# Weight loads and splits moved in three stages of a four-layer graph network

### Which function is being tuned?

```python
# layer 0: softmax aggregation over edges, then two dense layers
z = relu(batchnorm((agg + x) @ W1 + b1)) @ W2 + b2             # 768 -> 1536 -> 768
x = layernorm(x + (x + z))
# layer 1: two graph attentions (4 heads of 512, then 1 head of 768)
x = layernorm(x + gat(elu(gat(x, W1)), W2))
# layer 2: norm, two attentions (4 heads of 192, 2 heads of 96), join
xn = layer_norm(x) * g + b
out2 = gat(gat(xn, W1), W2)
x = layernorm(x + concat([x, out2]) @ Wu + bu)                 # 960 -> 768
# layer 3: two attentions (8 heads of 128, 1 head of 768), weights given as W.T
x = layernorm(x + gat(relu(gat(x, W1.T)), W2.T))
# gat: h = x @ W; e = leaky_relu(s_src[src] + s_dst[dst]); softmax per dst; sum over edges
```

### Which lines change?

In the first layer, the four first row tiles alternate between two sets of banks, and a transposition waits for the split before the last one; the weights' copies and splits all follow the four rows; the two small batch-norm rows move to GpSimd's queue, on which the bias and the reloaded rows now wait for the twelfth weight split, and the first two attention vectors for the rows of tiles 4 and 5. In the second place, three instead of two weight blocks are taken a unit, through a ring of three. In the third, the eight join blocks are split in units 0, 2, 4, 6, 10, 10, 11 and 11 instead of 0 to 7, the raw rows of the next projection lie in buffers of their own and are loaded from unit 5 on, and `invert` and `finish` of a unit stand one unit later, between `upper` and `greatest`. The start of the turned weights, FIRST_F, is 8 both before and after.

```diff
             def __init__(self, ctx, name, banks, K, F, S, heads=0, relu=False, bias_row=None, natural=0, turned=0,
-                         w_in=None, w_in_xt=False):
+                         w_in_xt=False):
                 self.name, self.banks, self.K, self.F, self.S, self.heads, self.relu = name, banks, K, F, S, heads, relu
...
                     if w_in_xt:
-                        w_in = self.xt_hi[:].rearrange("p r k n -> p (r k n)").bitcast(F32)
-                        w_in = w_in.rearrange("p (r k) -> p r k", r=turned)
-                    self.w_in = sb(ctx, f"{name}_w_in", [P, turned, K], F32) if w_in is None else w_in
+                        self.w_raw = [xt[:].rearrange("p r k n -> p (r k n)").bitcast(F32)
+                                      for xt in (self.xt_hi, self.xt_lo)[:turned]]
+                    else:
+                        w_in = sb(ctx, f"{name}_w_in", [P, turned, K], F32)
+                        self.w_raw = [w_in[:, r] for r in range(turned)]
                     self.w_loaded = [sem(f"{name}_w_loaded{r}") for r in range(turned)]
...
                     sp.wait_ge(self.a_summed, f - self.turned_ring + 1)
-                sp.dma_start(self.w_in[:, f % self.turned_ring], w_d[f * P:(f + 1) * P, :]
+                sp.dma_start(self.w_raw[f % self.turned_ring], w_d[f * P:(f + 1) * P, :]
                              ).then_inc(self.w_loaded[f % self.turned_ring], 16)
...
                     into = ps[:, at:at + self.S].rearrange("p (e h) -> p e h", e=2)[:, :, h]
-                    mm = pe.matmul(into, self.w_in[:, f % self.turned_ring, k * P:(k + 1) * P], self.att_t[:, :, f],
+                    mm = pe.matmul(into, self.w_raw[f % self.turned_ring][:, k * P:(k + 1) * P], self.att_t[:, :, f],
                                    start=(f == 0 and k == 0), stop=(f == self.FT - 1), skip_group_check=True)
...
                         at = (OUT_X + b) * BANK + (k - ka) * P
-                        mm = pe.transpose(ps[:, at:at + P], self.w_in[:, r, k * P:(k + 1) * P], ident[:])
+                        mm = pe.transpose(ps[:, at:at + P], self.w_raw[r][:, k * P:(k + 1) * P], ident[:])
                     mm.then_inc(self.w_turned, 1)
...
 
+
+                def turn_bank(n):
+                    return DOWN if n < CH[0][1] and n % 2 else TURN
+
                 def turn_beside_up(c, f):
...
                     def _(sp):
-                        for k in range(2):
-                            sp.dma_start(bn_rows[k * FT:(k + 1) * FT], bn_d[k].rearrange("(a b) -> a b", b=P)
-                                         ).then_inc(bn_in, 16)
                         for m in range(MW):
...
 
+                        for k in range(2):
+                            pool.dma_start(bn_rows[k * FT:(k + 1) * FT], bn_d[k].rearrange("(a b) -> a b", b=P)
+                                           ).then_inc(bn_in, 16)
+                        pool.wait_ge(w_split, 2 * KT)
                         pool.dma_start(b2, over_partitions(ins["L0_gnn_b2"])).then_inc(b2_in, 16)
...
                             load_again(i)
-                        load_att(0)
-                        load_att(1)
                         for i in range(T):
...
                             load_again(i + ROWS)
+                            if i in CH[1]:
+                                load_att(CH[1].index(i))
                         load_att(2)
...
                             n = order[way, i]
-                            if n:
-                                pe.wait_ge(turn_free, n)
+                            ahead = 1 if n < CH[0][1] else 0
+                            if n > ahead:
+                                pe.wait_ge(turn_free, n - ahead)
                             if way == "out":
...
                             for k in range(KT):
-                                at = TURN * BANK + k * P
+                                at = turn_bank(n) * BANK + k * P
                                 mm = pe.transpose(ps[:, at:at + P], of[:, k * P:(k + 1) * P], ident[:])
...
                         pe.wait_ge(bn_in, 32)
-                        pe.transpose(bank(DOWN, 2 * FT), bn_rows[:], ident[0:2 * FT, 0:2 * FT]).then_inc(bn_turned, 1)
+                        pe.transpose(bank(DOWN + 2, 2 * FT), bn_rows[:], ident[0:2 * FT, 0:2 * FT]).then_inc(bn_turned, 1)
                         for c, (t0, t1) in enumerate(CH):
...
                                 act.activation(xt[:, i, 0, a:z_].rearrange("p k n -> p (k n)"),
-                                               ps[:, TURN * BANK + a * P:TURN * BANK + z_ * P], ACT.Copy
+                                               ps[:, turn_bank(n) * BANK + a * P:turn_bank(n) * BANK + z_ * P], ACT.Copy
                                                ).then_inc(high, 1)
...
                             take("in", i)
-                            weights_high(i)
-                        for m in range(CH[0][1], KT):
+                        for m in range(KT):
                             weights_high(m)
...
                                 ins_ = v.tensor_tensor(xt[:, i, 1, a:z_].rearrange("p k n -> p (k n)"),
-                                                       ps[:, TURN * BANK + a * P:TURN * BANK + z_ * P],
+                                                       ps[:, turn_bank(n) * BANK + a * P:
+                                                          turn_bank(n) * BANK + z_ * P],
                                                        xt[:, i, 0, a:z_].rearrange("p k n -> p (k n)"), ALU.subtract)
...
                             split("in", i)
-                            weights_low(i)
                         v.wait_ge(bn_turned, 1)
-                        v.tensor_copy(bn[:].rearrange("p e f -> p (e f)"), bank(DOWN, 2 * FT)).then_inc(bn_saved, 1)
-                        for m in range(CH[0][1], KT):
+                        v.tensor_copy(bn[:].rearrange("p e f -> p (e f)"), bank(DOWN + 2, 2 * FT)).then_inc(bn_saved, 1)
+                        for m in range(KT):
                             weights_low(m)
...
                 banks = Banks("g5")
-                lin = Projection(ctx, "l2a", banks, D, H2 * C2, 2 * H2, heads=H2, natural=2)
+                lin = Projection(ctx, "l2a", banks, D, H2 * C2, 2 * H2, heads=H2, natural=3)
                 norm = RowNorm(ctx, "n1", x)
...
                         att.load_logc(sp, 0)
-                        for k in range(2):
+                        for k in range(3):
                             lin.sp_weights(sp, ins["L2_gnn_W1"], k)
...
                         for u in range(T):
-                            for k in range(2 * u + 2, min(2 * u + 4, lin.KT)):
+                            for k in range(3 * u + 3, min(3 * u + 6, lin.KT)):
                                 lin.sp_weights(sp, ins["L2_gnn_W1"], k)
...
                             att.highs(act, u + 1)
-                            for k in range(2 * u, min(2 * u + 2, lin.KT)):
+                            for k in range(3 * u, min(3 * u + 3, lin.KT)):
                                 lin.act_weights(act, k)
...
                             affine(u - 1)
-                            for k in range(2 * u, min(2 * u + 2, lin.KT)):
+                            for k in range(3 * u, min(3 * u + 3, lin.KT)):
                                 lin.v_weights(v, k)
-                            if 2 * u + 2 == lin.KT:
+                            if 3 * u + 3 == lin.KT:
                                 lin.v_score_weights(v)
...
                 join = Projection(ctx, "l2c", banks, K, D, 0, bias_row=ins["L2_gnn_bu"], natural=2)
-                lin = Projection(ctx, "l3a", banks, D, H4 * C4, 2 * H4, heads=H4, turned=2, w_in=join.w_in)
+                lin = Projection(ctx, "l3a", banks, D, H4 * C4, 2 * H4, heads=H4, turned=2, w_in_xt=True)
                 norm = RowNorm(ctx, "n3", x)
...
                 ROW, last = K % P, join.KT - 1
-                FIRST_F = join.KT
+                FIRST_F = LAST_HEAD - 2
+                JOIN_AT = [0, 2, 4, 6, LAST_HEAD, LAST_HEAD, LAST_HEAD + 1, LAST_HEAD + 1]
+                assert join.KT == len(JOIN_AT)
+
+                def join_now(s):
+                    return [k for k in range(join.KT) if JOIN_AT[k] == s]
 
...
                             att.load_unit(sp, u)
-                            if 2 + u < join.KT:
-                                join.sp_weights(sp, ins["L2_gnn_Wu"], 2 + u)
-                            if u == FIRST_F - 1:
-                                sp.wait_ge(join.w_split, join.KT)
+                            for k in range(2, join.KT):
+                                if JOIN_AT[k - 2] == u - 1:
+                                    join.sp_weights(sp, ins["L2_gnn_Wu"], k)
+                            if u == FIRST_F - 3:
                                 for f in range(2):
...
                             att.highs(act, s + 1)
-                            if s < join.KT:
```

(13 more changed lines are left out.)

### What does the profiler show before the change?

How to read it: one execution, slowest core, us unless ns; L and a number is a source line. 1 busy time by engine, 2 the same in 40 slices (tenths; PEclk the granted TensorE clock), 3 DMA queues, 4 the chain that set the end, 5 groups by cost and what they waited for, 6 DMA issues and landing times. The chain is left out here.

```text
span 2563.4 us, 38005 instructions
## 1 busy us (share of the span) xinstructions
PE 2345.4 (91%) x14696; PEld 1567.4 (61%) x14696; DVE 1661.5 (65%) x3280; ACT 993.8 (39%) x1799; POOL 42.0 (2%) x87
## 2 busy tenths in 40 slices
PE   5599969999998999999779989978899899999988
PEld 2244435755445555555446589968665599997655
DVE  7777535435447777778686577656443479995377
ACT  2433343332114333333222156545332357774231
POOL 0000000000000000000000000000000000000000
PEclk8799979999999999999889999988899899999989
DMA  2011143101003222130320055225000356661031
GB/s 85 34 52 44 65 139 130 38 28 60 17 36 109 85 87 97 52 107 32 123 99 11 1 204 189 99 89 195 31 1 1 121 185 227 220 216 59 13 116 43
DMA packets 59909, 226.83 MB, mean 88 GB/s; under 512 B 7303, under 2 KB 9867, under 8 KB 59610
## 3 DMA queue, kind: packets, MB, share of 16 engines
q1 hardware_dynamic: 55306, 204.08, 22.5%
q0 software_dynamic: 4432, 20.39, 2.4%
HBM read 202.72 MB, written 21.72 MB: 88 GB/s over the span
## 5 line engine op out<-in xcount | busy, mean ns | idle before, releaser
L1506 PE MATMUL ps<-feat,t3a_pt_hi 128*128 128x128 f32 x1600 | 195.6, 278 | 0.0
L1506 PEld LDWEIGHTS ps<-feat,t3a_pt_hi 128*128 128x128 f32 x1600 | 189.2, 195 | 0.0
L1508 PE MATMUL ps<-slots,t1a_pt_hi 128*128 128x512 f16 x400 | 152.1, 380 | 0.0
L1509 PE MATMUL ps<-slots,t1a_pt_hi 128*128 128x512 f16 x400 | 152.1, 380 | 0.0
L1510 PE MATMUL ps<-slots,t1a_pt_lo 128*128 128x512 f16 x400 | 152.0, 380 | 0.0
L418 PE MATMUL ps<-sm_hi,count_t 128*128 128x512 f16 x300 | 115.5, 385 | 30.8 <-DVE sm_lo L305 28.7
L1506 PE MATMUL ps<-feat,t2a_pt_hi 128*128 128x192 f32 x800 | 137.4, 327 | 0.0
L1548 ACT ACTIVATE t3a_pt_hi<-ps 128x512 f32<-128x512 f32 (+1 forms) x240 | 109.2, 527 | 61.3 <-PE ps L1487 60.6
L391 PE MATMUL ps<-hot_src,hot_dst 128*128 128x512 f16 (+1 forms) x612 | 123.9, 354 | 8.1 <-DVE hot_src L284 8.1
L1506 PEld LDWEIGHTS ps<-feat,t2a_pt_hi 128*128 128x128 f32 x800 | 129.9, 191 | 0.0
L1572 DVE SCALAR_TENSOR_TENSOR t3a_logit<-t3a_s_row,t3a_d_most,t3a_s_row_fifth 128x1280 f32<-128x1280 f32 x80 | 123.8, 1547 | 2.2 <-PE ps L1487 1.4
(11 more groups left out here) (406 smaller groups left out, 5694.2 us busy)
## 6 DMA issues: line engine op xcount, KB each, us to landing
t3a_logc<-bare_d SPq DMA_DIRECT2D x80, 640.0 KB, 3.9
t1a_logc<-logc_d SPq DMA_DIRECT2D x40, 640.0 KB, 3.9
t2a_logc<-logc_d SPq DMA_DIRECT2D x40, 640.0 KB, 3.9
t2b_logc<-logc_d SPq DMA_DIRECT2D x20, 640.0 KB, 4.4
slots<-in_L_gnn_W_dram SPq DMA_DIRECT2D x42, 256.0 KB, 2.9
bare_d<-logs SPq DMA_DIRECT2D x10, 640.0 KB, 2.9
logc_d<-logs SPq DMA_DIRECT2D x10, 640.0 KB, 4.2
t1b_logc<-logc_d SPq DMA_DIRECT2D x10, 640.0 KB, 5.5
```

What stands on the lines that cost most here:

```text
L1506: mm = pe.matmul(into, self.pt_hi[:, r, k], self.part_hi(k, h, a, z), start=first, stop=last)
L1508: pe.matmul(into, self.pt_hi[:, r, k], self.part_hi(k, h, a, z), start=first, stop=False)
L1509: pe.matmul(into, self.pt_hi[:, r, k], self.part_lo(k, h, a, z), start=False, stop=False)
```

### What were the times without the change?

| what | before |
|---|---|
| profiled execution, its own time | 2565.11 us |
| span of the trace | 2563.4 us |
| PE (TensorE matmul) busy | 2345.4 us, 91% |
| DVE (VectorE) busy | 1661.5 us, 65% |
| ACT (ScalarE) busy | 993.8 us, 39% |
| DVE `upper` L1572 in t3a, one | 1547 ns |
| DVE `greatest` L1582 in t3a, one | 1482 ns |
| ACT exponential L1532 in t3a, one | 1363 ns |

### What was expected?

With TensorE busy for 91% of the span in closed stages, only its idle time at the change was counted: 2567.6 - 5.5 + 2 - 6 = about 2558 us, range 2550 to 2566.

### Did it help?

New time over old: 0.9931, so faster.

The changed kernel takes 2551.4 us (median of 6 runs, 2550.95 to 2555.68) against 2569.77 us (6 runs, 2564.02 to 2572.58): ratio 0.9931, 95% interval 0.9916 to 0.9946, faster by 18.4 us in the medians. The two profiled executions differ by 14.2 us: 2565.11 us before is on the fast side of its runs, 2550.95 us after is the fastest of its own.

What follows compares the result with a forecast made beforehand.

Steps and rivals of the forecast that it cites:

- the three places: First layer, gain 5 to 6 us; three weight blocks a unit, loss about 2 us; the join, gain 6 us.
- The price of that place: Join: 4.9 us a unit falls to about 4.1, from sums awaited one unit later and splits moved; gain 6 us.
- half the splits go to units whose VectorE waits anyway: Join: half of the 0.95 us splits move into units where VectorE waits anyway; part of the 6 us gain.
- The first layer's term: First layer: two bank sets, rows first and earlier weights cut 14.9 us before the first product to about 9; gain 5 to 6.
- The second place's loss: Three weight blocks a unit: a third block loaded ahead of the second edge tile, already awaited 2.14 us; loss about 2 us.
- the six blocks, only moved forward: Second place: six blocks of about 3.1 us only come earlier; the first product, awaiting the last, moves little.
- The strongest way to the slower side: Second place holds back sums 6 us, late tile 2 us; bunched join blocks delay turned weights some 6 us: 2576 us; slower 0.05.

### Why was the prediction right, and where its terms were off?

The direction and the range were right: 2558 us, 2550 to 2566 us, was forecast from -5.5, +2 and -6 us in the three places, and 2551.4 us was measured. But that is near the edge of the range: a gain of 9.6 us was forecast and one of 18.4 us measured.

**The main cause is the place of one wait in VectorE's instruction order in the third stage.** In the kernel before, VectorE took the division of a unit directly after that unit's logit passes, and so waited for TensorE's sums of the same unit, 8.0 us in five waits of the first head, before it could start the logits that ScalarE and TensorE needed next. With the division one unit later, between the two logit passes of a later unit, the sums are finished when VectorE comes to them. Moving only these lines in the kernel before shortened the stage from 318.1 to 309.1 us and the time by 6.8 us (2567.62 to 2560.82 us); moving only them back in the changed kernel took the stage from 309.0 to 321.3 us and the time from 2551.4 to 2563.4 us.

**The price of that place was too small, and one of its two reasons was wrong.** I had put 6 us on it, at about 4.1 instead of 4.9 us a unit. By the prediction's own figures (3.6 us of VectorE's work and 0.95 us of split) these 0.8 us are 0.35 us of waiting for the sums and about 0.5 us of splits that move elsewhere. The stage gave 9.1 us in the traces. The pace of its first units was nearly as forecast, 4.34 us a unit, but the sum covered the eight splits only. Of the 8.0 us of waiting, 3.5 us lay between the first and the eighth split and the other 4.5 us outside. They show in two long steps: from unit 2 to unit 3, which fell from 7.9 to 5.9 us, and to unit 11, which fell from 8.2 to 6.5 us. From unit 2 to unit 11 it was 51.9 against 44.6 us. The step "half the splits go to units whose VectorE waits anyway" failed. With one weight block in each of units 0 to 7 and the new order, the same stretch took 45.0 us, and the whole stage 307.5 us, no more than with the spread blocks. Taking a 0.95 us split out of a unit did not help, because a split left in the other unit waited 1.1 us for ScalarE's high half. So more than half of the 6 us stood on a term that came to nothing, and the wait was worth more than all of it. That the sum came as near as it did is in part luck. The separate buffers and earlier loads of the raw rows brought nothing that shows either: with them and the old order the stretch was 51.9 us as before.

**The first layer's term was sized a little low for the right reason.** I had counted 5 to 6 us for two sets of banks and earlier weights. From the first row transposition to the first finished block of products ScalarE's start moved from 20.8 to 13.9 us, 6.9 us. With one bank set alone put back, the first product came 13.9 us after the first transposition, against 8.2 us: 5.7 us for the banks. With the loads alone put back (batch-norm rows ahead of the weights, GpSimd's loads at once) it came no later, but the weights behind it did, and the first block was finished 1.3 to 2.0 us later. I had counted the late first weight but not that the ones after it come 2.1 us apart. The Trainium skill's page "Perfetto Trace Analysis", section "Matmuls", says that independent groups should rotate through PSUM banks so that the evacuation of one overlaps the next; the runs agree, with 1.74 us of waiting for each row through one set and 0.46 us for the second pair through two. The Trainium skill's page "DMA: Bandwidth & Descriptors", section "Issuing engines are not separate DMA queues", says that loads of all queues share the same DMA engines; the run with the loads put back agrees as far as it goes: with GpSimd's loads issued at once again, the weights that SyncE issued between 330 and 350 us took 4.1 us to land in the median, against 3.2 us. Which of the loads held them back was not tested.

**The second place's loss was about right.** I had put 2 us on a third weight block loaded ahead of the second edge tile (t1b_logc), which VectorE's logit pass reads. That tile was awaited 3.58 us instead of 2.14 in the first pair of traces, 1.61 to 2.14 us against 3.58 to 4.26 us over eight, and the stage was 2.9 us longer in the mean. The late tile is 2.1 us of that, as forecast. That the six blocks, only moved forward, change little else held in the sum and not in its parts: the units behind the tile became 1.3 us shorter, and the last stretch of the stage 2.1 us longer, with a granted clock of 0.95 against 0.98 to 1.00. The forecast had neither. TensorE's wait of 6.0 us for the last weight's split before its first product went, but longer waits ahead of it took its place. With two blocks a unit put back the time was 2553.06 us, no gain, so the loss stands on the traces alone.

**What is left of 18.4 us.** The pair of traces differs by 14.2 us: 6.9 by the rows and loads, 9.1 by the third stage, 3.0 lost in the second. A fall of TensorE's clock in the trace of before adds 1.7, a later rise of it in a stage that was not changed takes 1.1 (granted 0.67 against 0.78 in the second 10 us of that stage), and 0.6 lie in two other unchanged pieces. The other 4 us are between the traced run of before (2565.1 us) and its median (2569.8 us). They may come from the third stage, since with the old order two traces gave 318.1 and 321.3 us and with the new order six gave 307.5 to 309.1 us, but no slower run of the kernel before was traced: this part isn't settled.

The strongest way to the slower side, late sums and late turned weights, did not come about: in the second place the first product came 1.9 us later (68.5 against 66.6 us from the start) and not 8, no wait for the bunched join blocks above 0.84 us was seen at unit 10, and the units with turned weights kept their pace of 10.0 us in the changed kernel's trace.

### What carries over to other kernels?

On an engine that takes its instructions in order, look at where in the order a wait for a slower engine stands, before asking how much work the engine has: moving a consumer one unit later, behind work that others wait for, gave 9 us in its stage, and moving the weight splits gave nothing. Where a row passes through transposition, copy and split, try a second set of banks, which was worth 5.7 us here; small loads that are needed later belong behind the ones that are needed first. Check a gain of 0.1 to 0.2% by the length of its stage in several traces; here the total did not show 2.9 us of one stage.

### What did the runs show that I had not expected?

The same short idle time of TensorE is followed by a fall of its clock in some executions and not in others. At the start of a wide projection, late in the first layer, TensorE waits 2.0 us in the trace before and 2.2 us after. The busy times of 20 us around it (us, PE, PEld, DVE, ACT, POOL, PEclk, DMA share, GB/s), before:

```profile
600.00:620.00 20.00, 17.97 (x79) 8.05 (x78) 12.83 (x32) 6.52 (x13) 0.54 (x1) 0.91 0.13 46
```

and after:

```profile
593.00:613.00 20.00, 17.85 (x86) 8.32 (x85) 13.82 (x34) 6.34 (x12) 0.54 (x1) 1.00 0.13 46
```

The mean granted clock was 0.91 in one, a part of the stretch at the lower level (1.2 GHz), and 1.00 (2.4 GHz) in the other; (1 - 0.91) x 20 = about 1.8 us of the first layer's 8.6 us are this. Six of the eight traces have such a fall here, with the changed and with the unchanged first layer, so it is no effect of the change. There is such scatter in the third place too. The 34 us after the first head in the third place, with the old order put back (321.3 us in all):

```profile
1757.80:1791.80 34.00, 31.18 (x208) 30.84 (x208) 20.06 (x33) 16.81 (x33) 0.00 (x0) 0.75 0.44 146
```

and in the kernel before (318.1 us):

```profile
1759.70:1793.70 34.00, 31.31 (x226) 30.89 (x225) 19.11 (x32) 14.30 (x29) 0.00 (x0) 0.82 0.56 200
```

With the same order and 31.2 and 31.3 us of TensorE busy, 208 and 226 matmuls were done. Over the whole place, the clock that was not granted, (1 - granted clock) x length, is 23.9 and 27.3 us in these two traces and 17.1 to 18.8 us in the six with the new order. So the order also goes with a higher clock. TensorE was idle in a part of that time, so how much of the gain lies in the clock is not shown.
